# First batch by halves of the heads, masks between scatters, expert numbers read earlier

## The edit

On SyncE the load of `gate_w` moves ahead of `Wk`, and the eight loads of `Wo` move to ScalarE's queue. The gate is centred and carried into `Wv` and `Wo` before the first scores. The keys and queries of batch 0 are projected and copied in two halves of the heads, and the first period has an order of its own on TensorE, ScalarE and VectorE. On GpSimd, in the period in which batch 15's scores are computed, the masks stand between the scatters, and the second norm's root behind the second mask. VectorE reads the first wave's expert numbers ahead of `residual(NB - 2)` instead of behind `norm2_stats(NB - 2)`. The declarations of semaphores are left out of the diff.

```diff
...
@@ -313,17 +317,11 @@
                 sp.dma_start(rows[:, b, :, 0:D], x[b].rearrange("(j p) d -> p j d", p=P)).then_inc(x_in[b], 16)
 
             load_x(0)
+            sp.dma_start(gw_sb[:, :], gate_w).then_inc(gate_in, 16)
             sp.dma_start(wk_sb[:, :], Wk).then_inc(wk_in, 16)
             load_x(1)
-            sp.dma_start(wq_sb[:, :], Wq).then_inc(attn_w, 16)
-            sp.dma_start(gw_sb[:, :], gate_w).then_inc(gate_in, 16)
-            sp.dma_start(wv_sb[:, 0:D], Wv).then_inc(attn_w, 16)
-
-            by_half = Wo.rearrange("(g c x) n -> g c x n", g=NG, x=2 * HD)
-            for c in range(GH):
-                for g in range(NG):
-                    at = STRIP * c + 2 * HD * g
-                    sp.dma_start(wo_sb[at:at + 2 * HD, 0:D], by_half[g, c]).then_inc(wo_in, 16)
+            sp.dma_start(wq_sb[:, :], Wq).then_inc(wq_in, 16)
+            sp.dma_start(wv_sb[:, 0:D], Wv).then_inc(wv_in, 16)
             for b in range(2, 6):
                 load_x(b)
             sp.dma_start(gb_sb[:, :], gate_b.partition_broadcast(P)).then_inc(bias_in, 16)
@@ -391,16 +389,25 @@
 
         @block.scalar
         def _(act):
+
+            by_half = Wo.rearrange("(g c x) n -> g c x n", g=NG, x=2 * HD)
+            for c in range(GH):
+                for g in range(NG):
+                    at = STRIP * c + 2 * HD * g
+                    act.dma_start(wo_sb[at:at + 2 * HD, 0:D], by_half[g, c]).then_inc(wo_in, 16)
+
             def copy_gate():
 
                 act.wait_ge(gate_step, 1)
                 nc.scalar.copy(wv_sb[:, D:DE], av[:, 0:E]).then_inc(gate_made, 1)
+
+            def copy_woT():
                 act.wait_ge(gate_step, 2)
                 nc.scalar.copy(woT[:, :], p7[:, 0:D]).then_inc(gate_made, 1)
 
             def copy_gated_output():
                 act.wait_ge(gate_step, 3)
-                nc.scalar.copy(wo_sb[:, D:DE], av[:, 0:E]).then_inc(gate_made, 1)
+                nc.scalar.copy(wo_sb[:, D:DE], av[:, E:2 * E]).then_inc(gate_made, 1)
 
             def square(b, g):
 
@@ -440,11 +447,24 @@
                         projected[:, :, 0:D].rearrange("p j (x r d) -> p j x r d", r=2, d=HD)[:, :, :, r, :])
                 ins.then_inc(v_ready, 1)
 
+            def half_keys(h, done, ready):
+
+                act.wait_ge(done, 1)
+                nc.scalar.activation(k_sb[0][0][:, h * L:(h + 1) * L], p5[:, h * L:(h + 1) * L], ACT.Copy,
+                                     scale=parity[:, 0:1]).then_inc(ready, 1)
+
+            def half_queries(h, done, ready):
+                act.wait_ge(done, 1)
+                nc.scalar.copy(q_sb[0][:, h * L:(h + 1) * L], p6[:, h * L:(h + 1) * L]).then_inc(ready, 1)
+
             copy_xnT(0)
+            copy_gate()
+            act.wait_ge(dve_const, 2)
+            half_keys(0, half_k, half_k_ready[0])
+            copy_woT()
+            half_queries(0, half_q, half_q_ready)
+            copy_gated_output()
             act.wait_ge(dve_const, 5)
-            part_k(0)
-            copy_q(0)
-            copy_gate()
             for p in PERIODS:
                 new, core, nxt = of(p, 0), of(p, CORE), of(p, -1)
                 choice = pair_of(p, CHOICE)
@@ -453,20 +473,27 @@
                 if choice is not None:
                     exponent(choice)
                 if core == 0:
-                    copy_gated_output()
+                    half_keys(1, k_done, k_ready[0])
+                    half_queries(1, q_done, q_ready)
+                    square(0, 1)
+                    copy_xnT(1)
                     place_v(0)
-                if new is not None and new > 0:
-                    copy_q(new)
-                if core is not None:
+                    square(0, 2)
+                    copy_q(1)
+                elif core is not None:
+                    if new is not None:
+                        copy_q(new)
                     square(core, 1)
-                if core is not None:
                     square(core, 2)
                 if new is not None and new > 0:
                     part_k(new)
+                if new is not None and new > 1:
                     place_v(new)
                 if core is not None:
                     square(core, 3)
-                if nxt is not None and nxt > 0:
+                if new == 1:
+                    place_v(1)
+                if nxt is not None and nxt > 1:
                     copy_xnT(nxt)
                 if p == NB:
                     exponent(NP - 2)
@@ -588,15 +615,15 @@
                 if p == NB:
 
                     scatter(send)
-                    scatter(send + 1)
-                    norm2_root(logits)
                 if core is not None:
                     mask(core, 0)
+                if p == NB:
+                    scatter(send + 1)
                 if roots1 is not None and roots1 > 0:
                     norm1_root(ln1_count(PAIR * roots1), slice(PAIR * roots1, PAIR * roots1 + PAIR))
                 if core is not None:
                     mask(core, 1)
-                if logits is not None and p < NB:
+                if logits is not None:
                     norm2_root(logits)
                 if core is not None:
                     mask(core, 2)
@@ -672,6 +699,12 @@
                 after(dve, scored, GROUPS * (b - 1))
                 nc.vector.tensor_scalar(k_sb[b % 2][1][:, :], p5[:, :], parity[:, 1:2], None, ALU.mult).then_inc(k_ready[1], 1)
 
+            def half_keys(h, taken, ready):
+
+                dve.wait_ge(taken, 1)
+                nc.vector.tensor_scalar(k_sb[0][1][:, h * L:(h + 1) * L], p5[:, h * L:(h + 1) * L], parity[:, 1:2], None,
+                                        ALU.mult).then_inc(ready, 1)
+
             def gate_x(b):
 
                 dve.wait_ge(v_ready, b + 1)
@@ -919,6 +952,13 @@
                     table_done(first, 0, tile_row)
                 new, late, tail, nxt = of(p, 0), of(p, LATE), of(p, TAIL), of(p, -1)
                 stats, logits, choice = pair_of(p, -4), pair_of(p, LOGITS), pair_of(p, CHOICE)
+                if p == 0:
+                    half_keys(0, half_k_ready[0], half_k_ready[1])
+                    norm1_apply(1)
+                    norm1_stats((2, 3), ln1_count(2))
+                    half_keys(1, k_ready[0], k_ready[1])
+                    norm1_stats((4, 5), ln1_count(4))
+                    gate_x(0)
                 if stats is not None and p > 0:
                     norm1_stats((PAIR * stats, PAIR * stats + 1), ln1_count(PAIR * stats))
                 if tail is not None:
@@ -928,19 +968,16 @@
                     route_sum(choice)
                     route_score(choice)
                     route_onehot(choice)
-                if nxt is not None and nxt > 0:
+                if nxt is not None and nxt > 1:
                     norm1_apply(nxt)
                 if late is not None:
                     spread(late)
                     divide(late)
                 if p == NB:
                     first_left(first)
-                if new is not None:
+                if new is not None and new > 0:
                     part_k(new)
                     gate_x(new)
-                if p == 0:
-                    norm1_stats((2, 3), ln1_count(2))
-                    norm1_stats((4, 5), ln1_count(4))
                 if choice is not None:
                     route_place(choice)
                     route_taken(choice)
@@ -1006,6 +1043,7 @@
                     tiles_packed(second)
                     table_done(second, 1, tile_row_b)
 
+            e = experts(dve, 0)
             residual(NB - 2)
             route_sum(NP - 2)
             spread(NB - 1)
@@ -1013,7 +1051,6 @@
             route_score(NP - 2)
             route_onehot(NP - 2)
             norm2_stats(NB - 2)
-            e = experts(dve, 0)
             dve.wait_ge(b1_ready, 1)
             for t in range(TILES):
                 relu_high(t, e[t])
@@ -1036,10 +1073,14 @@
             def score_group(b, g):
 
 
-                if g == 0:
+                if b == 0 and g == 0:
+                    pe.wait_ge(half_q_ready, 1)
+                if b == 0 and g < 2:
+                    pe.wait_ge(half_k_ready[g], 1)
+                if g == (2 if b == 0 else 0):
                     pe.wait_ge(q_ready, b + 1)
-                if g < 2:
-                    pe.wait_ge(k_ready[g], b + 1)
+                if b == 0 and g >= 2 or b > 0 and g < 2:
+                    pe.wait_ge(k_ready[g % 2], b + 1)
                 after(pe, squared, GROUPS * b + g)
                 q, k, at = q_sb[b % 2], k_sb[b % 2][g % 2], (g // 2) * L
                 for c in range(GH):
@@ -1086,6 +1127,10 @@
                     last = mm(p5[:, g * L:(g + 1) * L], wk_sb[:, g * P:(g + 1) * P], xnT[b % 2][:, :])
                 last.then_inc(k_done, 1)
 
+            def project_half(bank, weight, h, done):
+
+                mm(bank[:, h * L:(h + 1) * L], weight[:, h * P:(h + 1) * P], xnT[0][:, :]).then_inc(done, 1)
+
```

(61 more changed lines are left out.)

## The program it belongs to

```python
x = x + attention(layernorm(x))     # 16 batches, 256 tokens, 128 features, 16 heads of 16
x = x + experts(layernorm(x))       # 8 experts, 128 -> 512 -> 128
# attention, in chunks of 64:
A = einsum(q, k) ** 2 * lower_triangle        # q scaled by 16 ** -0.5
o = (earlier_chunks(phi_q, S) + A @ v) / (earlier_sums + A.sum(-1) + 1e-5)
return o @ Wo
# experts: softmax of the gate's logits, the two best scores are kept;
for i in range(8):
    wi = weight[:, i:i + 1]
    y = relu(x * wi @ w1[i] + b1[i]) @ w2[i] + b2[i]
    out = where(wi > 0, y, out)               # the last chosen expert wins
```

## The kernel as it stood

| what | before |
|---|---|
| time, median of 3 runs (lowest to highest) | 272.92 us (271.75 to 273.06) |
| the profiled execution, its span | 275.2 us, 273.4 us |
| busy share of the span: PE, DVE, ACT, POOL | 90%, 72%, 62%, 61% |
| first square begins; first square of batch 1 | 12.87 us; 23.18 us |
| a square (mean of 64); a mask (mean of 64); a scatter (mean of 32) | 1451 ns; 1114 ns; 1023 ns |
| second-norm root of batches 12 and 13 done; last mask done | 175.97 us; 180.23 us |
| the logits' addition (`logit`) at 177.13 us; the same at 196.21 us | 1.03 us; 0.19 us |
| granted TensorE clock, 173 to 177 us; 178 to 184 us; 186 to 190 us; 192 to 194 us | 1.00; 0.50; 1.00; 0.50 |

### Its profile

How to read it: one execution, slowest core, us unless ns; L and a number is a source line. 1 busy time by engine, 2 the same in 40 slices (tenths; PEclk the granted TensorE clock), 3 DMA queues, 4 the chain that set the end, 5 groups by cost and what they waited for, 6 DMA issues and landing times.

```text
span 273.4 us, 8979 instructions
## 1 busy us (share of the span) xinstructions
PE 245.8 (90%) x3045; PEld 199.7 (73%) x3045; DVE 197.7 (72%) x710; ACT 169.7 (62%) x313; POOL 165.9 (61%) x190
## 2 busy tenths in 40 slices
PE   0878999999999999999999998696999999999993
PEld 0765776777776777777677776445998999999993
DVE  5464475887799899899799798777788655555562
ACT  2477677676677777767867766624356556566550
POOL 6065463663777777777667767830477775454454
PEclk9999999999999999999999999959799999999999
DMA  3589999999940000000000000656266588676500
GB/s 93 161 275 343 360 352 329 353 352 322 298 159 20 12 12 21 9 17 22 2 22 21 2 22 20 172 157 175 77 182 177 140 243 274 170 209 175 149 29 9
DMA packets 31692, 40.57 MB, mean 148 GB/s; under 512 B 3442, under 2 KB 24468, under 8 KB 31648
## 3 DMA queue, kind: packets, MB, share of 16 engines
q1 hardware_dynamic: 29376, 35.76, 43.8%
q0 software_dynamic: 2272, 4.25, 4.5%
HBM read 17.98 MB, written 22.48 MB: 148 GB/s over the span
## 4 chain that ended last, share of the span: by engine, by line
PE 70%; ACT 17%; issue 5%; POOL 5%; DVE 2%; DMA 1%; SPq 0%; DVEq 0%; ACTq 0%; POOLq 0%
PE sc L1031 33%; PE p L1031 25%; ACT scores L409 17%; PE av L1031 9%; PE p L1034 3%; POOL expert_rows L567 2%; POOL scores L539 2%; DMA rows<-in_L_attn_hidden_states 1%; POOL out L580 1%; POOL rstd L556 0%; DVE u_sb L685 0%; ACT q_sb L426 0%; DVE xn L635 0%; DVE stats L623 0%; DVE oT L701 0%
## 5 line engine op out<-in xcount | busy, mean ns | idle before, releaser
L409 ACT ACTIVATE scores<-sc 128x1536 f32<-128x1536 f32 x64 | 92.8, 1451 | 45.7 <-PE sc L1031 45.7
L539 POOL TENSOR_SCALAR_AFFINE_SELECT scores<-scores 128x1024 f32<-128x1024 f32 x64 | 71.2, 1114 | 43.4 <-ACT scores L409 42.8
L1031 PE MATMUL sc<-q_sb,k_sb 32*128 32x256 f32 (+1 forms) x1024 | 60.3, 347 | 11.6 <-ACT scores L409 8.1
L1031 PEld LDWEIGHTS sc<-q_sb,k_sb 32*128 32x128 f32 x1024 | 48.2, 184 | 28.7 <-issue 16.9
L580 POOL DMA_INDIRECT out<-y_sb,xr x39 | 38.6, 989 | 26.8 <-DVE y_sb L972 20.9
L1031 PE MATMUL av<-scores,v_ext 128*32 128x256 f32 (+1 forms) x1024 | 50.4, 338 | 1.1 <-POOL scores L539 1.1
L489 ACT ACTIVATE hT<-sc,b_sb 128x128 f32<-128x128 f32 x78 | 24.5, 363 | 37.4 <-PE sc L1031 36.7
L1031 PE MATMUL sc<-xwT,w_t 128*128 128x128 f32 x312 | 42.3, 280 | 0.0
L1031 PEld LDWEIGHTS av<-scores,v_ext 128*32 128x32 f32 x1024 | 29.2, 112 | 17.4 <-issue 1.6
L960 DVE TENSOR_SCALAR hT<-sc,b_sb 128x128 f32<-128x128 f32 x78 | 23.9, 347 | 23.3 <-PE sc L1031 19.2
L567 POOL DMA_INDIRECT expert_rows<-rows,slot_i x32 | 32.7, 1023 | 11.6 <-issue 7.7
(11 more groups left out here) (133 smaller groups left out, 323.1 us busy)
## 6 DMA issues: line engine op xcount, KB each, us to landing
expert_rows<-pad_rows SPq DMA_DIRECT2D x11, 1572.0 KB, 18.7
w_t<-in_L_ffn_w SPq DMA_DIRECT2D x39, 256.0 KB, 3.2
xr<-expert_rows SPq DMA_DIRECT2D x39, 65.5 KB, 2.3
rows<-in_L_attn_hidden_states SPq DMA_DIRECT2D x16, 128.0 KB, 2.8
out<-y_sb,xr POOLq DMA_INDIRECT x39, 3.0
b_sb<-in_L_ffn_b SPq DMA_DIRECT2D x1, 512.0 KB, 4.1
expert_rows<-rows,slot_i POOLq DMA_INDIRECT x32, 2.5
wk_sb<-in_L_attn_Wk SPq DMA_DIRECT2D x1, 128.0 KB, 2.8
```

What stands on the lines that cost most here:

```text
L409: nc.scalar.activation(scores[g][:, :, :, :].rearrange("p c a t -> p c (a t)"), sc[:, :, 0:SW], ACT.Square, scale=Q_SCALE).then_inc(square ...
L539: nc.gpsimd.affine_select(out=scores[g][:, :, 0:2, :], in_=scores[g][:, :, 0:2, :], compare_op=ALU.is_ge, fill=0.0, base=0, pattern=[[0, G ...
L1031: return nc.tensor.matmul(o, lhsT=l, rhs=r, start=start, stop=stop)
```

## Expected

The prediction took the filling at the start and the turn to the experts near 176 us to set the time. It summed 272.9 - 0.2 (start) - 0.6 (turn) = 272.1 us, range 270.5 to 273.7.

## Measured

The edit hardly moved the run time (+0.5%).

The change made the kernel slightly slower: 274.99 us median against 273.51 us for the kernel before (41 runs of each), a ratio of 1.005 with a 95% interval of 1.0031 to 1.007. The ratios leave out executions in a slower state, more than 1.5% above the fastest of their kernel, so a ratio can differ from the quotient of the two medians beside it. Single executions scatter widely, 271.61 to 276.93 us before and 272.99 to 277.01 us after, and this matters for the reading: the profiled execution of the kernel before, at 275.2 us, was one of its longer ones. Both traces have a span of 273.4 us, so a comparison of the two spans says nothing; parts of them have to be compared, and more executions.

The account below looks back on a forecast made before the run.

Parts of the forecast that it names:

- First squares 0.6 to 1.6 us earlier, and the start 0.2 us better: Start: halved keys and queries bring the first square 0.6 to 1.6 us earlier; the first period leaves net -0.2 us.
- The new first period adds 0.9 us: Start: work grouped around the fourth scores, 1.9 and 2.2 us against windows of 1.5 us, adds 0.9 us.
- The load of batch 1's rows 0.5 us later: Start: the gate's load goes ahead of batch 1's, which landed at 4.46 us, making it about 0.5 us later.
- The rival of the forecast: Wo's late loads hold the gate's transpose, about +1.0 us, and the turn brings nothing: 273.9 us; chance of slower 0.13.
- The turn gives 0.6 us: Near 176 us: about -0.6 us at VectorE's first relu, and as much at the first down projection.
- The delay of VectorE ahead of the expert numbers: Turn: the root behind two masks and slow logits bring VectorE to the expert numbers some 1 us later.
- The low clock stays, as TensorE waits for VectorE's transpose instead: Turn: the 0.50 clock, for stretches on both sides of the gap, stays, as TensorE now waits for VectorE's transpose.

Follow-up runs that it names:

- new start alone: The changed kernel with GpSimd's order and VectorE's expert numbers put back as in the kernel before; 274.64 us, ratio 1.0047.
- new turn to the experts alone: The kernel before with masks between the scatters, root behind the second mask and expert numbers ahead of the residual, its start untouched; 274.76 us, ratio 1.0058.
- the old kernel and the eight products: The kernel before plus eight matrix products that nothing reads, from about 2.4 us on; 271.77 us, ratio 0.9967.
- the gate behind the halves: New start alone, with centring behind the third half projection and the gate's output behind the first scores; 276.17 us, ratio 1.0121.
- the masks and the root alone: The kernel before with only GpSimd's order changed: masks between the scatters, second norm's root behind the second mask; 274.11 us, ratio 1.0035.
- the expert numbers alone: The kernel before with only VectorE's expert numbers moved ahead of the residual; 272.98 us, ratio 1.0003.
- the start alone with the eight products: New start alone plus eight matrix products that nothing reads, from about 2.4 us on; 274.39 us, ratio 1.0023.

## Review

### Why the prediction was wrong

**What made the kernel slower.** Two losses, each shown by a run of one half of the change: with the new start alone the kernel took 1.0047 (1.0015 to 1.0078) of the time before, about 1.3 us more, and with the new turn to the experts alone 1.0058 (1.0027 to 1.009), about 1.6 us more.

At the turn the traces show this cause: both of its parts lengthen VectorE's path to `oT`, the transposed attention output of batch 15, about 0.5 us through the later root and 1.07 us through the earlier reading of the expert numbers, and a typical execution could absorb 0.57 us of that. In the two profiles with the whole new turn `oT` came 17.7 us after batch 15's first square; with the old turn it came after 16.1 to 16.7 us in four profiles of five. TensorE waited 2.1 us for it and went on at the lower of its two clock levels (granted clock 0.50). So the first down projection began 0.23 us later than with the start alone and was done 0.95 to 0.99 us later. The rest of the 1.6 us was not traced.

At the start the new order of the first period costs 0.98 us when TensorE is fast: in two kernels in which eight products that nothing reads had made it fast, batch 1's first square stood 11.30 us behind batch 0's instead of 10.32 us. When TensorE was slow with either start, the halved projections won 1.06 us and the order cost 0.96 us, which cancel. How often each case occurs is not shown, so the order is a shown cause in the first case, and its share of the 1.3 us is open.

**First squares 0.6 to 1.6 us earlier, and the start 0.2 us better: wrong.** The forecast counted projections and copies and did not ask how fast TensorE would be for the scores. With TensorE slow, the first square came at 12.90 us against 13.96 us with the old start, 1.06 us earlier, as forecast. In three of the four profiles with the old start, left as it was, TensorE became fast in time, and the first square came at 12.87 to 13.02 us: against that nothing was won. In the two kernels with the eight products it came at 11.23 us in both, because there the copies of the keys waited for VectorE's fills of `v_ext`. In the changed kernel three half projections with the gate's product between them took as long as the full width before (3.64 against 3.68 us). All three profiles with the halved start and no extra products show the first scores at the slow speed. This does not show that the new start lengthens the slow time, for there are few profiles, and chip and speed go together in them: without the products, all three profiles made on one chip were slow, with the old start too, and both made on another were fast. The Trainium skill, "TensorE: Matmul & The Clock Gate", Part 1, says that the default state is throttled and activity releases the throttle, at a point that varies from run to run by 500 ns either way. The traces agree with the release: products issued from 2.45 us on made the projections behind them fast (two halves in 0.60 us instead of 1.19). The variation was far larger here: the same code became fast near 11.5 us in one execution and near 16.5 us in another.

**The new first period adds 0.9 us: right.** 0.98 and 0.96 us in two pairs.

**The load of batch 1's rows 0.5 us later: right in kind.** They landed at 5.14 us instead of 4.46, and at 4.88 us in the run with the start alone. The rival of the forecast, that the loads of `Wo` on ScalarE's queue would land late and hold the gate's transpose, is not seen in the changed kernel, where that transpose waited for no load; only with the eight products in front of the start alone did it wait 0.38 us for one.

**The turn gives 0.6 us: wrong, and in sign.** This is the step that failed most. The forecast subtracted a wait of 1.48 us on VectorE that belonged to that one execution, in which low-clock weighings held VectorE up; with the start alone the wait was 0.57 us. Several pieces were forecast rightly: TensorE began the weighings of batch 15 earlier (7.47 us after that batch's first square instead of 8.43), the root moved (done 9.38 us after the same square, before 7.30 us), the logits were slow beside a mask (1.03 us), and the first relu of VectorE came 0.4 us earlier in the changed kernel than with the start alone (with the turn alone 0.04 us). The delay of VectorE ahead of the expert numbers, put at some 1 us, was 0.5 us. But the first down projection did not follow the relu: TensorE's second tile stands behind batch 15's output projection and so behind `oT`. The forecast took it as a gain of 0.6 us, and it was done 0.95 to 0.99 us later.

**The low clock stays, as TensorE waits for VectorE's transpose instead: right in the wait, half right in the clock.** Of the two stretches at the lower clock the one up to 184.6 us was gone in the changed kernel. The other came earlier: in the two profiles with the whole new turn the clock fell in the 2 us wait for `oT` and stayed low for 5 to 6 us of full work. The mean granted clock was at least 0.990 in 35 of 52 executions of the kernel before, in 9 of 12 with the start alone, 8 of 12 with the old kernel and the eight products and 3 of 4 with the gate behind the halves. It was so in 4 of 12 with the masks and the root alone, 3 of 12 with the expert numbers alone, 0 of 12 with the whole turn alone and 9 of 43 of the changed kernel. One run does not fit: the start alone with the eight products has the old turn and was at least 0.990 in 1 of 9. The means of the kernel before and the changed one, 0.991 and 0.986, differ by 0.5%, which would be 1.4 us of TensorE's time at full speed, close to the measured 1.5 us. But most of the loss stays when executions of like clock are compared. At 0.990 or more the changed kernel took 273.82 us on average (9 executions) against 272.99 us (35), below it 275.14 us (34) against 274.07 us (17). So 0.8 to 1.1 us are lost at like clock, and the more frequent low clock makes up some 0.5 us, an estimate from these means.

**What stays open.** The masks alone (1.0035) and the numbers alone (1.0003) can't be told from no change. The two halves' ratios would add up to 1.0105, twice what the whole change measured; the lower ends of their intervals add up to 1.0042, just below the 1.005 of the whole, so whether the two losses overlap is not settled. Each half was profiled once, and the middle of the kernel, where the change touches nothing, also varied: from batch 4's first square to batch 8's lay 41.57 to 42.52 us in the nine profiles. Differences of some tenths of a microsecond between two traces are within that. The forecast range of 270.5 to 273.7 us was also centred near a median of three executions, 272.92 us, that 41 executions put at 273.51.

### What to carry to other kernels

A wait seen in one trace is a budget only if other executions have it too: before work is moved into an idle stretch, ask whether that stretch was itself made by a slow engine in that execution. Work moved ahead on an engine that others soon wait for is paid in full beyond the wait that it fills (here 1.07 us of work met 0.57 us of wait), even where the engine had idle time further on. When TensorE sits idle before its first projection, a few products that nothing reads may be worth more than a finer split of the projections: eight of them, on the kernel before, measured 0.9967 (0.993 to 1.0004), where the split and its new order measured 1.0047 (1.0015 to 1.0078). The first interval just includes no change, so this is a hint.

### What the runs showed of the hardware

The granted-clock column did not show the slow start. In the changed kernel it reads 1.00 from 4 to 24 us, although the scores of 16 instructions took 1.60 us at 11.42 us and 0.94 us at 18.26 us; only durations tell. The time at which TensorE became fast, with the same code up to there, was near 11.5 us in the profiled execution before and near 16.5 us in that of the kernel with the new turn alone. No run tells whether the chip or the execution made this. It moved batch 1's first square by 2.04 us, more than the whole change did to the time.
